# Three matmul groups of a Mamba and FFN layer each issued one block later

## The chip, the cores and the metric
One Trainium2 chip, eight cores. The time is device microseconds of the slowest core. Cores 2b and 2b+1 both run the whole sequence of batch element b; the host takes one half of the rows from each. So every core does the same work, and no core waits for another.

## The reference
The input x is (4, 8192, 1024) float32.
```
x = x + mamba(layernorm(x))
x = x + ffn(layernorm(x))

mamba(x): xn = layernorm(x) * ln_w + ln_b
          xi, z = split(xn @ W_in)            # 1024 -> 2 x 2048
          u = silu(causal_conv4(xi) + conv_b)
          dt_r, B, C = split(u @ W_xproj)     # 2048 -> 64 + 64 + 64
          delta = softplus(dt_r @ W_dt + b_dt)
          h[t] = h[t-1] * exp(delta * A) + delta * u * B   # 64 states
          y = (h . C + u * D) * silu(z)
          return x + y @ W_out
ffn(x):   wg, wu, wd = int weights / 127      # 1024 -> 3072 -> 1024
          return (silu(x @ wg.T) * (x @ wu.T)) @ wd.T
```

## The kernel before
Each core goes through its 8192 rows in 32 chunks of 256 rows (T = 256, two tiles of 128). Once, before the chunks, the weights are converted to bfloat16 and written to scratch in device memory (about 0.9 ms). Each chunk then streams all of them again. A chunk has these stages, one after the other:

1. Layer norm, transposes, and the input projection over 16 blocks of 128 channels: xi matmuls (L393) into psA, convolution, silu, a cast into `ubf_sb` (two halves), and two xdbl matmuls (L431, L434) that accumulate in psC over all blocks.
2. delta for 16 blocks (L466 to L486).
3. The scan over 16 groups of 4 states x 16 blocks (L508 to L615).
4. The output projection over 16 blocks: two transposes of y (L646), y1f (L654), eight z matmuls (L663), silu (L671), the product y1bf (L676), and four output matmuls of 512 columns (L688) that accumulate in psE and psF.
5. Residual, layer norm and transposes (L701 to L759).
6. The FFN over 24 blocks of 128 hidden units: eight gate matmuls (L773) into psB, silu (L780), eight up matmuls (L787) into the same tile psB, the product hh (L795), and four down matmuls (L808) that accumulate in psE and psF.
7. The result (L820) and its store.

Nothing reorders the program: each engine runs its list in the order in which the Python code writes it, and waits on one counting semaphore per engine (PE, ACT, DVE) and one for all loads (LD). All DMAs are issued from SyncE's queue.

A weight load goes into one half of a double buffer, chosen by the block's parity. Its issue waits for the last matmul that read this half, as recorded at that point of the Python code, for instance in the FFN:
```
em.wait("sync", PE, last.get(f"wffn_rd_{par}", 0))   # L763
dma(wg_s[...], wgb[...]); dma(wu_s[...], wub[...])
ldn = dma(wd_s[...], wdb[...])
em.wait("tensor", LD, ldn)                           # L767
```
`wffn_rd_{par}` is set behind the down matmuls (L814), `wout_rd_{par}` behind the output matmuls (L693), `wxi_rd_{par}` behind the xi matmuls (L398). A load is 256 KB; a block has one in the input projection, two in the output projection, three in the FFN.

Two habits of the emitter matter. A wait on LD is raised to the count of all loads issued so far:
```
if sem in DMA_SEMS:
    val = self.cnt[sem]
    self.pend[sem] = max(self.pend[sem], val)
```
And before SyncE issues a further load, it waits until the loads that some engine has been told to wait for have landed (`pend`). A wait that its engine has passed already is not written a second time.

Of the kernel before, what the change touches and what calls it, by code (L numbers as in the profile page):

```python
# [21 lines left out]
T = 256  # L22
TT = T // 128
W = G * (T + 1)
HF = 3072
NHC = 24
EPS = 1e-5
FS = float(1.0 / 127.0)
# [63 lines left out]
def build_nc(nch=L // T, dbg=False):  # L92
# [39 lines left out]
    em = Em()  # L132
    es = contextlib.ExitStack()
    with es:
        sb = lambda name, shape, dt=F32: es.enter_context(nc.sbuf_tensor(name, shape, dt))
        wxp_sb = sb("wxp_sb", [128, NDB * 256], BF16)
# [22 lines left out]
        big1 = sb("big1", [128, DM])  # L159
# [6 lines left out]
        ubf_sb = sb("ubf_sb", [128, 2 * T], BF16)  # L166
# [15 lines left out]
        y1bf_sb = sb("y1bf_sb", [128, T], BF16)  # L182
        x2_sb = sb("x2_sb", [128, TT * DM])
        xn3f_sb = sb("xn3f_sb", [128, TT * KC * 128], BF16)
        sfn_sb = sb("sfn_sb", [128, 256])
        hh_sb = sb("hh_sb", [128, 256], BF16)

        ssp_sb = cvb
        xn3t_sb = xn2tm
# [132 lines left out]
        for c in range(NCH):  # L322
            em.barrier()

            for tt in range(TT):
# [54 lines left out]
                        in_=psT[:, k * 128:(k + 1) * 128], func=AF.Copy))  # L380
                last["xn2fm_wr"] = ev

            for db in range(NDB):
                par = db % 2
                em.wait("sync", PE, last.get(f"wxi_rd_{par}", 0))
# [25 lines left out]
                for k in range(1, 4):  # L411
# [16 lines left out]
                em.wait("tensor", DVE, ub)  # L428
                if db == 0:
                    em.wait("tensor", ACT, last.get("xdbl_ps_rd", 0))  # L430
                em.op("tensor", PE, 1, lambda E, d=db, p=par: E.matmul(  # L431
                    out=psC[:, 0:T], lhsT=wxp_sb[:, d * 256:d * 256 + 128],
                    rhs=ubf_sb[:, p * T:(p + 1) * T], start=(d == 0), stop=False))
                pe_d = em.op("tensor", PE, 1, lambda E, d=db, p=par: E.matmul(  # L434
                    out=psC[:, T:2 * T], lhsT=wxp_sb[:, d * 256 + 128:d * 256 + 256],
                    rhs=ubf_sb[:, p * T:(p + 1) * T], start=False, stop=(d == NDB - 1)))
                last[f"ubf_rd_{par}"] = pe_d
            last["u_wr"] = uu
            xdbl_pe = em.cnt[PE]

# [67 lines left out]
            for grp in range(NGRP):  # L508
# [24 lines left out]
                for db in range(NDB):  # L533
                    par = db % 2
# [93 lines left out]
            if dbg and c == 0:  # L628
                em.wait("sync", DVE, yacc_dve)
                em.op("sync", OUT, 16, lambda E: E.dma_start(  # L630
                    out=dbg_outs["d_yacc"], in_=yacc_sb[:]))

            for db in range(NDB):
                par = db % 2
                em.wait("sync", PE, last.get(f"wout_rd_{par}", 0))
# [26 lines left out]
                for kc in range(KC):  # L662
# [12 lines left out]
                em.wait("vector", PE, last.get("y1bf_rd", 0))  # L675
                y1b = em.op("vector", DVE, 1, lambda E: E.tensor_mul(  # L676
                    out=y1bf_sb[:], in0=y1f_sb[:], in1=sz_sb[:]))
                last["sz_rd"] = y1b
                em.wait("tensor", DVE, y1b)
                em.wait("tensor", LD, lwo)  # L680
                if db == 0:
                    em.wait("tensor", DVE, last.get("om_ps_rd", 0))
                pe_o = 0
                for tt in range(TT):
                    dstp = psE if tt == 0 else psF
                    for half in range(2):
                        pe_o = em.op("tensor", PE, 1, lambda E, d=db, t=tt, hf=half,
                                     ds=dstp, p=par: E.matmul(  # L688
                            out=ds[:, hf * 512:(hf + 1) * 512],
                            lhsT=y1bf_sb[:, t * 128:(t + 1) * 128],  # L690
                            rhs=woutb[:, p * DM + hf * 512:p * DM + (hf + 1) * 512],
                            start=(d == 0), stop=(d == NDB - 1)))
                last[f"wout_rd_{par}"] = pe_o  # L693
                last["y1bf_rd"] = pe_o
                if dbg and c == 0:
                    em.wait("sync", DVE, y1b)
                    last["y1f_dump"] = em.op("sync", OUT, 16, lambda E, d=db: E.dma_start(
                        out=dbg_outs["d_y1"][:, d * T:(d + 1) * T], in_=y1f_sb[:]))
            om_pe = em.cnt[PE]

            for tt in range(TT):  # L701
# [56 lines left out]
                last["xn3_ps_rd"] = ev  # L758
                last["xn3f_wr"] = ev  # L759

            for hc in range(NHC):
                par = hc % 2
                em.wait("sync", PE, last.get(f"wffn_rd_{par}", 0))  # L763
                dma(wg_s[:, hc * 1024:(hc + 1) * 1024], wgb[:, par * 1024:(par + 1) * 1024])
                dma(wu_s[:, hc * 1024:(hc + 1) * 1024], wub[:, par * 1024:(par + 1) * 1024])
                ldn = dma(wd_s[:, hc * DM:(hc + 1) * DM], wdb[:, par * DM:(par + 1) * DM])
                em.wait("tensor", LD, ldn)  # L767
                em.wait("tensor", ACT, last["xn3f_wr"])
                em.wait("tensor", DVE, last.get("g_ps_rd_dve", 0))
                em.wait("tensor", ACT, last.get("g_ps_rd", 0))  # L770
                pe_g = 0
                for kc in range(KC):
                    pe_g = em.op("tensor", PE, 1, lambda E, k=kc, p=par: E.matmul(  # L773
                        out=psB[:, 0:256],
                        lhsT=wgb[:, p * 1024 + k * 128:p * 1024 + (k + 1) * 128],
                        rhs=xn3f_sb[:, k * T:(k + 1) * T],
                        start=(k == 0), stop=(k == KC - 1)))
                em.wait("scalar", PE, pe_g)
                em.wait("scalar", DVE, last.get("sfn_rd", 0))
                sg = em.op("scalar", ACT, 1, lambda E: E.activation(  # L780
                    out=sfn_sb[:], in_=psB[:, 0:256], func=AF.Silu,
                    scale=ko_sb[:, 6:7]))
                last["g_ps_rd"] = sg
                em.wait("tensor", ACT, sg)
                pe_u = 0
                for kc in range(KC):
                    pe_u = em.op("tensor", PE, 1, lambda E, k=kc, p=par: E.matmul(  # L787
                        out=psB[:, 0:256],
                        lhsT=wub[:, p * 1024 + k * 128:p * 1024 + (k + 1) * 128],
                        rhs=xn3f_sb[:, k * T:(k + 1) * T],  # L790
                        start=(k == 0), stop=(k == KC - 1)))
                em.wait("vector", PE, pe_u)
                em.wait("vector", ACT, sg)
                em.wait("vector", PE, last.get("hh_rd", 0))
                hhv = em.op("vector", DVE, 1, lambda E: E.scalar_tensor_tensor(  # L795
                    out=hh_sb[:, 0:256], in0=psB[:, 0:256],
                    scalar=FS, in1=sfn_sb[:], op0=ALU.mult, op1=ALU.mult))
                last["sfn_rd"] = hhv
                last["g_ps_rd_dve"] = hhv
                em.wait("tensor", DVE, hhv)  # L800
                pe_dn = 0
                if hc == 0:
                    em.wait("tensor", DVE, last.get("x3_ffn_rd", 0))
                for tt in range(TT):
                    dstp = psE if tt == 0 else psF
                    for half in range(2):
                        pe_dn = em.op("tensor", PE, 1, lambda E, h=hc, t=tt, hf=half,
                                      ds=dstp, p=par: E.matmul(  # L808
                            out=ds[:, hf * 512:(hf + 1) * 512],
                            lhsT=hh_sb[:, t * 128:(t + 1) * 128],  # L810
                            rhs=wdb[:, p * DM + hf * 512:p * DM + (hf + 1) * 512],
                            start=(h == 0), stop=(h == NHC - 1)))
                last["hh_rd"] = pe_dn
                last[f"wffn_rd_{par}"] = pe_dn  # L814
            ffn_pe = em.cnt[PE]
            for tt in range(TT):
                em.wait("vector", PE, ffn_pe)
# [75 lines left out]
```

How the kernel before makes its waits and increments, by code:

```python
    def replay(self, eng, E, sems):  # L82
        for item in self.q[eng]:
            if item[0] == "W":
                E.wait_ge(sems[item[1]], item[2])
            elif item[0] == "I":
                item[3](E).then_inc(sems[item[1]], item[2])
            else:
                item[1](E)
```

## Time and profile before
| | us |
|---|---|
| median of 3 runs (lowest, highest) | 68419.06 (68404.02, 68423.75) |
| profiled execution, its own time | 68394.54 |
| its span, slowest core (of 68310.2 to 68392.9) | 68392.9 |
| VectorE busy | 45932.8 (67%) |
| TensorE busy, matmuls | 23484.3 (34%) |
| ScalarE busy | 21917.1 (32%) |

The mean granted clock of TensorE is 0.59 of full speed on every core. Busy time of an engine is an average over stages that are limited by different things, so each stage has to be read by itself. In the views, PE is TensorE, DVE VectorE, ACT ScalarE, and SPq the queue of SyncE; an L with a number is a line of the kernel.

### The profile page before, as it was taken

The numbers are of one execution on the slowest core, as the hardware profiler recorded it, in microseconds if no ns is written. First come the engines' busy times: TensorE is split into PE (matmuls) and PEld (weight loads), VectorE is DVE, ScalarE is ACT, GpSimd is POOL, SyncE is SP. The second block draws the span as 40 slices with busy tenths as digits, with TensorE's granted clock in tenths as the row PEclk, the third lists the DMA queues.
The fourth block names the chain that finished last, engine by engine and source line by source line (L and its number), as shares of the span: only waits on it lengthen the run. The fifth ranks groups of instructions, "written<-read, shape, count | busy, mean of one in ns | idle before, by whom it ended". The sixth has DMA issues, their size and how long they took to land.

```text
span 68392.9 us, 471728 instructions; the slowest of 8 cores (68310.2 to 68392.9 us)
## 1 busy us (share of the span) xinstructions
PE 23484.3 (34%) x96840; PEld 14324.5 (21%) x96840; DVE 45932.8 (67%) x47672; ACT 21917.1 (32%) x49093; POOL 0.2 (0%) x4
## 2 busy tenths in 40 slices
PE   1333333333333333333333333333333333333333
PEld 0221222222222222222122222222222222222222
DVE  3677666676666766667766667666676666776667
ACT  1333333333333333333333333333333333333333
POOL 0000000000000000000000000000000000000000
PEclk8555555555555555555555555555555555555556
DMA  2000000000000000000000000000000000000000
GB/s 60 21 17 5 20 21 21 21 1 20 21 21 21 6 16 21 21 21 14 8 20 21 21 19 2 20 21 21 21 3 19 21 21 21 9 12 21 21 21 18
DMA packets 696462, 1239.11 MB, mean 18 GB/s; under 512 B 152082, under 2 KB 156306, under 8 KB 693652
## 3 DMA queue, kind: packets, MB, share of 16 engines
q1 hardware_dynamic: 693652, 1208.93, 5.5%
q8 instruction: 874, 14.32, 0.1%
q14 instruction: 1936, 15.86, 0.1%
HBM read 1141.54 MB, written 67.11 MB: 18 GB/s over the span
## 4 chain that ended last, share of the span: by engine, by line
DVE 61%; PE 19%; issue 8%; ACT 6%; DMA 3%; DVEq 2%; ACTq 0%; SPq 0%
DVE h L576 28%; DVE dbu L561 15%; DVE yacc_sb L609 12%; PE psA L598 8%; DVE dbu L570 2%; PE psE L519 2%; DVEq L85 2%; ACT dec L542 2%; PE psA L663 1%; PE psA L393 1%; DVE cvb L412 1%; DMA wdb<-wd_s 1%; PE psB L787 1%; PE psB L773 1%; ACT bbc_sb L528 1%
## 5 line engine op out<-in xcount | busy, mean ns | idle before, releaser
L598 PE MATMUL psA<-idf_sb,h 128*128 128x128 f32 x32768 | 9481.3, 398 | 35443.5 <-DVE h L576 33939.0
L576 DVE TENSOR_TENSOR_SCAN h<-dec,dbu 128x1028 f32<-128x1028 f32 x8192 | 18842.5, 2300 | 879.4 <-DVE dbu L570 49.3
L542 ACT ACTIVATE dec<-delta_sb,a_sb 128x256 f32<-128x256 f32 x32768 | 16670.7, 509 | 3114.6 <-ACT dec L542 81.1
L598 PEld LDWEIGHTS psA<-idf_sb,h 128*128 128x128 f32 x32768 | 5335.1, 191 | 40115.7 <-issue 40115.7
L561 DVE TENSOR_TENSOR dbu<-du_sb,bbc_sb 128x1024 f32<-128x1024 f32 x8192 | 10040.8, 1226 | 3584.1 <-ACT dec L542 2712.4
L550 ACT ACTIVATE hstate_sb<-h 128x4 f32<-128x4 f32 x8160 | 1698.0, 208 | 23919.8 <-DVE h L576 23875.1
L609 DVE SCALAR_TENSOR_TENSOR yacc_sb<-psA,ctm_sb,yacc_sb 128x512 f32<-128x512 f32 x8192 | 6150.9, 751 | 4139.9 <-PE psA L598 3783.3
L598 PE MATMUL psB<-idf_sb,h 128*128 128x128 f32 x32768 | 7727.5, 382 | 451.6 <-DVE yacc_sb L609 438.2
L609 DVE SCALAR_TENSOR_TENSOR yacc_sb<-psB,ctm_sb,yacc_sb 128x512 f32<-128x512 f32 x8192 | 6150.5, 751 | 928.1 <-DVE yacc_sb L609 41.8
L598 PEld LDWEIGHTS psB<-idf_sb,h 128*128 128x128 f32 x32768 | 5560.1, 201 | 1467.7 <-issue 882.5
L795 DVE SCALAR_TENSOR_TENSOR hh_sb<-psB,sfn_sb 128x256 bf16<-128x256 f32 x768 | 326.3, 425 | 3796.0 <-PE psB L787 3796.0
L528 ACT ACTIVATE bbc_sb<-psE 128x512 f32<-128x512 f32 x1024 | 611.6, 597 | 6775.0 <-PE psE L519 6726.8
L570 DVE COPY dbu<-hstate_sb 128x4 f32<-128x4 f32 x8192 | 1411.0, 172 | 867.3 <-DVE dbu L561 28.8
L780 ACT ACTIVATE sfn_sb<-psB,ko_sb 128x256 f32<-128x256 f32 x768 | 364.2, 474 | 3449.5 <-PE psB L773 3449.1
L408 DVE TENSOR_SCALAR cvb<-xib,convw_sb 128x256 f32<-128x256 f32 x512 | 181.0, 354 | 1888.0 <-ACT xib L403 1888.0
L519 PE MATMUL psE<-row_sb,ones_sb 1*128 1x512 f32 x2048 | 1356.5, 793 | 88.2 <-ACT big L477 88.2
L676 DVE TENSOR_TENSOR y1bf_sb<-y1f_sb,sz_sb 128x256 bf16<-128x256 f32 x512 | 217.8, 425 | 1447.9 <-ACT sz_sb L671 1447.9
L787 PE MATMUL psB<-xn3f_sb,wub 128*128 128x256 bf16 x6144 | 883.6, 292 | 678.5 <-ACT sfn_sb L780 678.5
L654 DVE SCALAR_TENSOR_TENSOR y1f_sb<-u_sb,dvec_sb,psA 128x256 f32<-128x256 f32 x512 | 246.2, 481 | 1282.9 <-PE psA L646 1282.9
L671 ACT ACTIVATE sz_sb<-psA 128x256 f32<-128x256 f32 x512 | 196.6, 384 | 2843.1 <-PE psA L663 2842.8
L663 PE MATMUL psA<-xn2fm,wzbuf 128*128 128x256 bf16 x4096 | 939.4, 407 | 413.4 <-DVE y1f_sb L654 413.4
L482 DVE TENSOR_TENSOR delta_sb<-big,cvb 128x256 f32<-128x256 f32 x512 | 217.8, 425 | 1208.1 <-ACT big L477 1208.1
(102 smaller groups left out, 13268.0 us busy)
## 6 DMA issues: line engine op xcount, KB each, us to landing
wgb<-wg_s SPq DMA_DIRECT2D x768, 256.0 KB
wub<-wu_s SPq DMA_DIRECT2D x768, 256.0 KB
wdb<-wd_s SPq DMA_DIRECT2D x768, 256.0 KB
wstream<-wxi_s SPq DMA_DIRECT2D x512, 256.0 KB
woutb<-wout_s SPq DMA_DIRECT2D x512, 256.0 KB
wzbuf<-wz_s SPq DMA_DIRECT2D x512, 256.0 KB
xt_sb<-x SPq DMA_DIRECT2D x128, 512.0 KB
out<-big SPq DMA_DIRECT2D x64, 512.0 KB, 2.6
```

Of the source, the lines that this page charges most:

```text
L85: E.wait_ge(sems[item[1]], item[2])
L519: pe_b = em.op("tensor", PE, 1, lambda E, hf=half: E.matmul(out=psE[:, hf * 512:(hf + 1) * 512], lhsT=ones1_sb[:], rhs=row_sb[:, hf * 512: ...
L528: ev_b = em.op("scalar", ACT, 1, lambda E, hf=half, bp=bpar: E.activation(out=bbc_sb[:, bp * 1024 + hf * 512:bp * 1024 + (hf + 1) * 512], ...
L542: E.activation(out=dd[:, g * (T + 1) + 1:(g + 1) * (T + 1)], in_=delta_sb[:, d * T:(d + 1) * T], func=AF.Exp, scale=a_sb[:, d * N + n:d * ...
L550: hh=h_sb[phq]: E.activation(out=hstate_sb[:, d * N + g0 * G:d * N + (g0 + 1) * G], in_=hh[:].rearrange("p (g t) -> p g t", g=G)[:, :, T], ...
L561: E.tensor_tensor(out=dp, in0=du_sb[:, d * T:(d + 1) * T].unsqueeze(1).broadcast_to([128, G, T]), in1=bbc_sb[:, bp * 1024:(bp + 1) * 1024] ...
L570: E.tensor_copy(out=dd[:].rearrange("p (g t) -> p g t", g=G)[:, :, 0], in_=hstate_sb[:, d * N + g0 * G:d * N + (g0 + 1) * G]))
L576: E.tensor_tensor_scan(out=hh[:], data0=dd[:], data1=bb[:], initial=0.0, op0=ALU.mult, op1=ALU.add))
L598: lambda E, qq=hqs[q], qi=q, gg=g, t=tt, r=rt: E.matmul(out=r[:, qi * 128:(qi + 1) * 128], lhsT=h_sb[qq][:, gg * (T + 1) + 1 + t * 128: gg ...
L609: E.scalar_tensor_tensor(out=yacc_sb[:, t * DI + qb * 128:t * DI + qb * 128 + 512], in0=r[:, 0:512], scalar=ctm_sb[:, t * N + n:t * N + n ...
L663: pe_z = em.op("tensor", PE, 1, lambda E, k=kc, p=par: E.matmul(out=psA[:, 256:256 + T], lhsT=wzbuf[:, p * 1024 + k * 128:p * 1024 + (k + ...
L787: pe_u = em.op("tensor", PE, 1, lambda E, k=kc, p=par: E.matmul(out=psB[:, 0:256], lhsT=wub[:, p * 1024 + k * 128:p * 1024 + (k + 1) * 128 ...
```

## The change
Three groups of matmuls are no longer issued in their own block's turn but kept as pending and issued in the next block's turn.

- xdbl (L431, L434): issued in block db+1, behind its waits and ahead of its xi matmuls.
- output projection (L688): block db's are issued in block db+1, behind the z matmuls and behind the code of y1bf. `y1bf_sb` gets two halves.
- down (L808): block hc's are issued in block hc+1, behind the up matmuls. `hh_sb` and the silu's result get two halves; the latter now lies in `big1`. Gate and up of even blocks go to psB, of odd blocks to psA.

The records `wout_rd_{par}` and `wffn_rd_{par}`, for which the loads wait, are set where the matmuls are issued, so they move too. The last pending group is issued behind each loop. The work itself is unchanged.

```diff
@@ input projection
+            def flush_xdbl():
+                d, p, ub = last["pending_xdbl"]
+                em.wait("tensor", DVE, ub)
...
+                last[f"ubf_rd_{p}"] = pe_d
...
                 em.wait("tensor", LD, lw)
                 em.wait("tensor", ACT, last["xn2fm_wr"])
                 em.wait("tensor", ACT, last.get("xi_ps_rd", 0))
+                if last.get("pending_xdbl") is not None:
+                    flush_xdbl()
                 pe_x = 0
...
+                last["pending_xdbl"] = (db, par, ub)
@@ output projection
+            def flush_wout():
+                d, p, y1b, lwo = last["pending_wout"]
+                em.wait("tensor", DVE, y1b)
+                em.wait("tensor", LD, lwo)
...
+                last[f"wout_rd_{p}"] = pe_o
+                last[f"y1bf_rd_{p}"] = pe_o
+                last["pending_wout"] = None
...
+                if last.get("pending_wout") is not None:
+                    flush_wout()
+                last["pending_wout"] = (db, par, y1b, lwo)
@@ FFN
+            def flush_down():
+                h, p, hhv = last["pending_down"]
+                em.wait("tensor", DVE, hhv)
...
+                last[f"hh_rd_{p}"] = pe_dn
+                last[f"wffn_rd_{p}"] = pe_dn
+                last["pending_down"] = None
...
-                em.wait("tensor", DVE, last.get("g_ps_rd_dve", 0))
-                em.wait("tensor", ACT, last.get("g_ps_rd", 0))
+                em.wait("tensor", DVE, last.get(f"g_dve_{par}", 0))
+                em.wait("tensor", ACT, last.get(f"g_act_{par}", 0))
+                gu_ps = psB if par == 0 else psA
...
+                if last.get("pending_down") is not None:
+                    flush_down()
                 em.wait("vector", PE, pe_u)
...
+                last["pending_down"] = (hc, par, hhv)
+            flush_down()
```

## Rows read from the trace of the kernel before

**Rows 1.** The page's first line: span and instructions of the slowest core.
```profile
span 68392.9 us, 471728 instructions; the slowest of 8 cores (68310.2 to 68392.9 us)
```

**Rows 2.** Page, part 4: shares of the chain that ended last, by line.
```profile
DVE h L576 28%; DVE dbu L561 15%; DVE yacc_sb L609 12%; PE psA L598 8%; DVE dbu L570 2%; PE psE L519 2%; DVEq L85 2%; ACT dec L542 2%; PE psA L663 1%; PE psA L393 1%; DVE cvb L412 1%; DMA wdb<-wd_s 1%; PE psB L787 1%; PE psB L773 1%; ACT bbc_sb L528 1%
```

**Rows 3.** Waits of SyncE's queue: releaser, us in total, times, longest us.
```profile
SPq L85 <- PE psF L688: 8878.3, 448, 209.9
SPq L85 <- PE psA L393: 3085.7, 448, 13.3
SPq L85 <- PE psF L808: 2958.7, 704, 17.1
```

**Rows 4.** Windows: length; PE, PEld, DVE, ACT, POOL busy; clock; DMA share; GB/s.
```profile
32273.00:32374.00 101.00, 65.31 (x224) 29.86 (x222) 14.50 (x32) 7.43 (x17) 0.00 (x0) 0.51 0.24 78
32396.00:32440.00 44.00, 32.93 (x124) 16.12 (x122) 2.55 (x6) 4.13 (x7) 0.00 (x0) 0.50 0.27 89
32442.00:32520.00 78.00, 48.97 (x328) 29.00 (x328) 7.22 (x17) 7.78 (x17) 0.00 (x0) 1.00 0.50 167
```

**Rows 5.** Chain in the output stage: start us, us, what.
```profile
32272.83 0.42 PE psA L646 x2
...
32275.52 1.28 ACT L671
...
32286.38 0.44 PE psA L646 x2
...
32287.60 1.88 PE psA L663 x8
...
32290.80 1.01 PE psE L688 x2
...
32292.67 0.44 PE psA L646 x2
```

**Rows 6.** Chain in the FFN at half clock.
```profile
30305.18 1.72 PE psB L773 x8
...
30307.71 1.88 PE psB L787 x8
...
30310.39 1.01 PE psE L808 x2
...
30312.26 1.72 PE psB L773 x8
```

**Rows 7.** Timeline in the FFN at full clock: start, us, engine, instruction, idle before.
```profile
30342.88 0.59 PE L808 MATMUL psF<-wdb,hh_sb 128*128 128x512 bf16 x2
...
30343.60 0.32 SPq L204 DMA_DIRECT2D wgb<-wg_s  x1
...
30348.36 1.03 PE L773 MATMUL psB<-xn3f_sb,wgb 128*128 128x256 bf16 x8 [0.29 <-DMA wdb<-wd_s]
...
30350.22 1.03 PE L787 MATMUL psB<-xn3f_sb,wub 128*128 128x256 bf16 x8 [0.82 <-ACT sfn_sb L780]
```

**Rows 8.** Timeline of SyncE's issues where each waits for the landing before it.
```profile
32069.83 0.34 SPq L204 DMA_DIRECT2D woutb<-wout_s  x1
...
32073.12 0.32 SPq L204 DMA_DIRECT2D woutb<-wout_s  x1
...
32382.16 0.33 SPq L204 DMA_DIRECT2D wgb<-wg_s  x1
...
32386.72 0.32 SPq L204 DMA_DIRECT2D wgb<-wg_s  x1
```

**Rows 9.** Timeline of TensorE at the start of an FFN stage.
```profile
32395.65 1.86 PE L773 MATMUL psB<-xn3f_sb,wgb 128*128 128x256 bf16 x8 [3.16 <-ACT xn3f_sb L755]
32399.56 1.86 PE L787 MATMUL psB<-xn3f_sb,wub 128*128 128x256 bf16 x8 [2.05 <-ACT sfn_sb L780]
```

**Rows 10.** Gate matmuls of all chunks, grouped by line: busy us, mean ns.
```profile
L773 PE MATMUL psB<-xn3f_sb,wgb 128*128 128x256 bf16 x6144 | 918.9, 299 | 191.4 <-ACT xn3f_sb L755 102.2 <-DMA wdb<-wd_s 80.2
```

**Rows 11.** Line 773 alone: duration in ns, min/median/max, first and last start.
```profile
L773 PE MATMUL psB<-xn3f_sb,wgb x6144: 269/273/421, 2892.5 to 68380.3; 128*128 128x256 bf16 x199
```

More of the change, by code:

```diff
@@ L381, in build_nc @@
                 last["xn2fm_wr"] = ev
+            last["pending_xdbl"] = None
+            def flush_xdbl():
+                d, p, ub = last["pending_xdbl"]
+                em.wait("tensor", DVE, ub)
+                if d == 0:
+                    em.wait("tensor", ACT, last.get("xdbl_ps_rd", 0))
+                em.op("tensor", PE, 1, lambda E, d=d, p=p: E.matmul(
+                    out=psC[:, 0:T], lhsT=wxp_sb[:, d * 256:d * 256 + 128],
+                    rhs=ubf_sb[:, p * T:(p + 1) * T], start=(d == 0), stop=False))
+                pe_d = em.op("tensor", PE, 1, lambda E, d=d, p=p: E.matmul(
+                    out=psC[:, T:2 * T], lhsT=wxp_sb[:, d * 256 + 128:d * 256 + 256],
+                    rhs=ubf_sb[:, p * T:(p + 1) * T], start=False, stop=(d == NDB - 1)))
+                last[f"ubf_rd_{p}"] = pe_d
+                last["pending_xdbl"] = None
             for db in range(NDB):
@@ L427, in build_nc @@
                     out=ubf_sb[:, p * T:(p + 1) * T], in_=u_sb[:, d * T:(d + 1) * T]))
[L428 to L437, printed above, removed]
+                last["pending_xdbl"] = (db, par, ub)
+            flush_xdbl()
             last["u_wr"] = uu
@@ L631, in build_nc @@
                     out=dbg_outs["d_yacc"], in_=yacc_sb[:]))
+            last["pending_wout"] = None
[3 more added lines that the diff above has]
+                em.wait("tensor", LD, lwo)
+                if d == 0:
+                    em.wait("tensor", DVE, last.get("om_ps_rd", 0))
+                pe_o = 0
+                for tt in range(TT):
+                    dstp = psE if tt == 0 else psF
+                    for half in range(2):
+                        pe_o = em.op("tensor", PE, 1, lambda E, d=d, t=tt, hf=half,
+                                     ds=dstp, p=p: E.matmul(
+                            out=ds[:, hf * 512:(hf + 1) * 512],
+                            lhsT=y1bf_sb[:, p * T + t * 128:p * T + (t + 1) * 128],
+                            rhs=woutb[:, p * DM + hf * 512:p * DM + (hf + 1) * 512],
+                            start=(d == 0), stop=(d == NDB - 1)))
+                last[f"wout_rd_{p}"] = pe_o
+                last[f"y1bf_rd_{p}"] = pe_o
+                last["pending_wout"] = None
             for db in range(NDB):
@@ L674, in build_nc @@
                 em.wait("vector", ACT, szv)
-                em.wait("vector", PE, last.get("y1bf_rd", 0))
-                y1b = em.op("vector", DVE, 1, lambda E: E.tensor_mul(
-                    out=y1bf_sb[:], in0=y1f_sb[:], in1=sz_sb[:]))
+                em.wait("vector", PE, last.get(f"y1bf_rd_{par}", 0))
+                y1b = em.op("vector", DVE, 1, lambda E, p=par: E.tensor_mul(
+                    out=y1bf_sb[:, p * T:(p + 1) * T], in0=y1f_sb[:], in1=sz_sb[:]))
                 last["sz_rd"] = y1b
[L679 to L694, printed above, removed]
+                if last.get("pending_wout") is not None:
+                    flush_wout()
+                last["pending_wout"] = (db, par, y1b, lwo)
                 if dbg and c == 0:
@@ L759, in build_nc @@
                 last["xn3f_wr"] = ev
+            last["pending_down"] = None
+            def flush_down():
+                h, p, hhv = last["pending_down"]
+                em.wait("tensor", DVE, hhv)
+                if h == 0:
+                    em.wait("tensor", DVE, last.get("x3_ffn_rd", 0))
+                pe_dn = 0
+                for tt in range(TT):
+                    dstp = psE if tt == 0 else psF
+                    for half in range(2):
+                        pe_dn = em.op("tensor", PE, 1, lambda E, h=h, t=tt, hf=half,
+                                      ds=dstp, p=p: E.matmul(
+                            out=ds[:, hf * 512:(hf + 1) * 512],
+                            lhsT=hh_sb[:, p * 256 + t * 128:p * 256 + (t + 1) * 128],
+                            rhs=wdb[:, p * DM + hf * 512:p * DM + (hf + 1) * 512],
+                            start=(h == 0), stop=(h == NHC - 1)))
+                last[f"hh_rd_{p}"] = pe_dn
+                last[f"wffn_rd_{p}"] = pe_dn
+                last["pending_down"] = None
             for hc in range(NHC):
@@ L768, in build_nc @@
                 em.wait("tensor", ACT, last["xn3f_wr"])
[L769 to L770 removed]
+                em.wait("tensor", DVE, last.get(f"g_dve_{par}", 0))
+                em.wait("tensor", ACT, last.get(f"g_act_{par}", 0))
+                gu_ps = psB if par == 0 else psA
                 pe_g = 0
                 for kc in range(KC):
[L773 to L774 removed]
+                    pe_g = em.op("tensor", PE, 1, lambda E, k=kc, p=par, gp=gu_ps: E.matmul(
+                        out=gp[:, 0:256],
                         lhsT=wgb[:, p * 1024 + k * 128:p * 1024 + (k + 1) * 128],
@@ L778, in build_nc @@
                 em.wait("scalar", PE, pe_g)
-                em.wait("scalar", DVE, last.get("sfn_rd", 0))
-                sg = em.op("scalar", ACT, 1, lambda E: E.activation(
-                    out=sfn_sb[:], in_=psB[:, 0:256], func=AF.Silu,
+                em.wait("scalar", DVE, last.get(f"sfn_rd_{par}", 0))
+                sg = em.op("scalar", ACT, 1, lambda E, p=par, gp=gu_ps: E.activation(
+                    out=sfn_sb[:, p * 256:(p + 1) * 256],
+                    in_=gp[:, 0:256], func=AF.Silu,
                     scale=ko_sb[:, 6:7]))
-                last["g_ps_rd"] = sg
+                last[f"g_act_{par}"] = sg
                 em.wait("tensor", ACT, sg)
@@ L786, in build_nc @@
                 for kc in range(KC):
-                    pe_u = em.op("tensor", PE, 1, lambda E, k=kc, p=par: E.matmul(
-                        out=psB[:, 0:256],
+                    pe_u = em.op("tensor", PE, 1, lambda E, k=kc, p=par, gp=gu_ps: E.matmul(
+                        out=gp[:, 0:256],
                         lhsT=wub[:, p * 1024 + k * 128:p * 1024 + (k + 1) * 128],
@@ L791, in build_nc @@
                         start=(k == 0), stop=(k == KC - 1)))
+                if last.get("pending_down") is not None:
+                    flush_down()
                 em.wait("vector", PE, pe_u)
                 em.wait("vector", ACT, sg)
[L794 to L814, printed above, removed]
+                em.wait("vector", PE, last.get(f"hh_rd_{par}", 0))
+                hhv = em.op("vector", DVE, 1, lambda E, p=par, gp=gu_ps: E.scalar_tensor_tensor(
+                    out=hh_sb[:, p * 256:(p + 1) * 256],
+                    in0=gp[:, 0:256],
+                    scalar=FS, in1=sfn_sb[:, p * 256:(p + 1) * 256],
+                    op0=ALU.mult, op1=ALU.mult))
+                last[f"sfn_rd_{par}"] = hhv
+                last[f"g_dve_{par}"] = hhv
+                last["pending_down"] = (hc, par, hhv)
+            flush_down()
             ffn_pe = em.cnt[PE]
```

7 lines of the change are left out of this document (4 added, 3 removed).

## The prediction

> **What bounds the kernel now.** I read the page first. The profiled execution spans 68392.9 us on its slowest core [rows 1], 68394.54 us by its own timer; the median of the three runs is 68419.06 us, 24.5 us above. The sum below is made against the profiled execution, and 24.5 us are added at the end. Of the chain that ended last, four lines of the scan stage (L576, L561, L609, L598) hold 63% [rows 2], and the change doesn't touch them. So it can only act on the remaining stages of each of the 32 chunks: input projection, output projection, FFN.
>
> Second view, the waits of SyncE's queue, which issues every weight load. It waited 448 times for an input projection matmul, 448 times for the last output projection matmul (L688) and 704 times for the last down matmul (L808) [rows 3]. 448 is 14 blocks x 32 chunks and 704 is 22 x 32: from the third block on, each weight load is released by the matmuls that used the same half of the double buffer two blocks before. What the reader is to see: the place of L688 and L808 in TensorE's order decides when the next weights are requested.
>
> Third, stages and their clock. In the output stage TensorE is busy 65.31 of 101 us at a granted clock of 0.51; in the FFN 32.93 of the first 44 us at 0.50, then 48.97 of 78 us at 1.00 [rows 4]. Half clock is 1.2 GHz, 1.00 is 2.4 GHz.
>
> Fourth, the chains. One output block takes 6.29 us (32286.38 to 32292.67), strictly in series: y transposes, y1f, z, silu, y1bf, output matmuls [rows 5]. Sixteen blocks and the table load of the first (1.28 us at 32275.52 [rows 5]) make an output stage of 101.9 us. One FFN block at half clock takes 7.08 us from gate to gate (30305.18 to 30312.26) [rows 6]. At full clock 328 matmuls at 20 a block are 16.4 blocks in 78 us, 4.76 us each [rows 4].
>
> **Input projection (xdbl deferred).** The two xdbl matmuls of block db-1 were already directly ahead of block db's xi matmuls in TensorE's order, and they still are. Only their place relative to two waits changes: they now stand behind the wait for weights db. Those weights are requested when the xi matmuls of db-2 are done, as before (the 448 waits on L393 [rows 3]), one whole block ahead. Cost 0. The cover is that block; a single load is half of the pair that lands in 3.29 us [rows 8]. If it were late, the two xdbl matmuls would wait with the xi matmuls, which wait for the same count anyway.
>
> **Output projection (L688 deferred by a block).** New order on TensorE: y(db), z(db), out(db-1). Removed from the path: the stretch from the end of z to the start of the output matmuls, 32287.60+1.88 to 32290.80, 1.32 us [rows 5]; it now lies beside out(db-1), which takes 1.71 us (4 matmuls; 3.59 us for down and gate back to back less 1.88 [rows 5, 6]). Added: SyncE requests the weights of db only after out(db-2), and out(db-2) now stands behind z(db-1). The next thing on TensorE after it is y(db) and then z(db), which waits for exactly these weights; the wait takes the count of all loads issued, both of them. The prefetch distance of one block has gone: the double buffer is in use on both sides until just before the data are wanted.
> From the end of the output matmuls to the start of z: 0.13 us to SyncE's issue (the same step in the FFN, 30342.88+0.59 to 30343.60 [rows 7]), 3.29 us from that issue to SyncE's next one, which waits for this pair's landing (32069.83 to 32073.12 [rows 8]), and some 0.09 us more for TensorE to start after a landing: 3.51 us. y and y1f, 1.22 us (32286.38 to 32287.60 [rows 5]), hide under it. Cycle: 3.51 + 1.88 + 1.71 = 7.10 us instead of 6.29.
> A chunk: y(0) to y(1) about 4.5 us (32272.83 to the table load at 32275.52, its 1.28 us, the silu after it [rows 5]), then 1.22, then z(1) and out(0) 3.59: 9.3. Fourteen cycles of 7.10 are 99.4. out(15) follows, 1.71, its y1bf being ready 1.32 us after z. Sum 110.4 against 101.9: +8.5 us, x32 = +272 us.
>
> **FFN (down deferred by a block, psA and psB in turn).** Removed: the product hh, 30307.71+1.88 to 30310.39, 0.80 us a block [rows 6]. The second PSUM tile removes nothing more: up(hc) overwrites the tile of gate(hc) and still waits for the silu. Writing silu's result into big1 costs nothing: big1 is idle in this stage. Added: TensorE's order is gate(hc-1), up(hc-1), down(hc-2), gate(hc). SyncE requests the three loads of hc only once down(hc-2) is finished, and gate(hc) comes next on TensorE and waits for all three. So the whole landing time of 768 KB stands open, 22 times a chunk, with nothing on TensorE beside it. Queued behind this gate are the silu, up, hh, and everything else of the stage.
> The landing: at the start of the stage, three loads and SyncE's wait for them take 4.56 us (32382.16 to 32386.72 [rows 8]). Where TensorE already caught up with them at full clock, the end of down to the start of gate was 4.89 us (30343.47 to 30348.36, released by the DMA [rows 7]). I take 0.13 + 4.56 + 0.09 = 4.78 us, since the requests will be sparser than there; as the upper bound I keep 0.4 us more than that, for loads that meet those of other cores.
> Half clock: gate to up is 1.88 + 0.81 (30306.90 to 30307.71) = 2.69, up and down back to back 3.59 [rows 6]. Cycle 4.78 + 2.69 + 3.59 = 11.06 us. Full clock: gate to up 1.86 (30348.36 to 30350.22 [rows 7]), up and down about 1.90: cycle 8.54 us.
> Which clock? No row shows this pattern. Full clock came in the FFN only after the 44 us of TensorE being busy 75% of the time; the output stage with 65% stayed at 0.51 [rows 4]. In the new cycle it is busy 5.4 of 11.06 us, 49%. It is nearer to the output stage, so I take half clock for all of the FFN.
> The Trainium skill, TensorE: Matmul & The Clock Gate, section on HAM oscillation, describes this case: a DMA wait between bursts of matmuls sends the clock back to half in every tile. By that rule the sum is the one made here; without it, it is the full-clock rival below. No row of before shows it.
> A chunk at half clock: gate(0) to up(0) 3.91 with its table load (32395.65 to 32399.56 [rows 9]), up(0) 1.71, gate(1) to up(1) 2.69, up(1) and down(0) 3.59: 11.9. Then 22 x 11.06 = 243.3, then down(23), 1.71: 256.9 us. Before, the clock rises at another point in each chunk. Over all of them the mean gate matmul is 299 ns [rows 10], between 269 at full clock (the least of this line) and 421 at half (its most) [rows 11], so a fifth of the blocks run at half: 0.2 x 7.08 + 0.8 x 4.76 = 5.22 us, x24 = 125.3 us. Difference +131.6 us a chunk, x32 = +4211 us.
> The Trainium skill, DMA: Bandwidth & Descriptors, section on the anatomy of one DMA, gives about 2.0 us plus the bytes over 436 GB/s (for another issuing path). For 786 KB that is an estimate of 3.8 us against 4.56 measured here, for 524 KB 3.2 against 3.29. By the page the total would be some 570 us less; the measured durations decide.
>
> **Sum.** 68394.5 + 272 + 4211 = 72877.5, plus 24.5: 72,900 us, 6.6% slower.
>
> **The rivals.**
> *Hidden loads (the other side).* If the loads were in time, for instance because they are released by another event than L688 and L808, the output cycle would be 1.22 + 3.59 = 4.81: 4.5 + 15 x 4.81 + 1.71 = 78.4, -23.5 us a chunk. The FFN would save 0.80 at half clock, and at full clock reach the loads' own pace of some 4.6: 0.2 x 0.80 + 0.8 x 0.16 = 0.29, x24 = -7. Together -970 us: 67,450. The change begins to pay where the stretch from the deferred matmuls to z is under 2.7 us (3.51 - 7.10 + 6.29), and from down to gate under 0.8 us. For it speaks only that the waits for weights are rare today; against it the counts 448 and 704 [rows 3] and the landing of 3.3 and 4.6 us [rows 8].
> *Full clock in the FFN.* 22 x 8.54 + 11.9 + 0.9 = 200.7, +75.4 us a chunk, 2413 in all, and 272 in the output stage: 71,100. For it: this stage reaches it now. Against it: the wait of nearly 5 us in each block.
> *Full clock in part.* Up and down stand back to back for 3.59 us, longer than any burst of the output stage. If the clock rose within them, some 0.85 us of a cycle would go, 600 us in all: 72,300.
> *Slower landing.* All eight cores now wait for the same memory; with 0.4 us more in the FFN and 0.3 in the output stage: 282 + 134 us more, 73,320.
> *No effect.* The landing just covers what the deferral saves: a matter of chance between these, 68,420.
>
> **How the numbers follow.** Chances: forecast 0.73, part of the clock 0.09, slower landing 0.07, full clock 0.06, hidden loads 0.04, no effect 0.01. The range goes from the part-clock case, 72,300, to the slower landing, 73,350; it leaves out full clock, hidden loads and no effect, 0.11, and some tails. A change of 0.2%, 137 us, is about what this measurement can tell from none. Faster 0.04, same 0.01, slower 0.95.
>
> **What would show it.** After the change: the wait for the DMA of wdb ahead of the gate matmuls, now rare, becomes 700 waits of nearly 5 us, and one of z on wzbuf of about 2.3 us appears 448 times; SyncE's issues are 11 us apart in the FFN and 7.1 in the output stage; the gate matmuls' mean rises from 299 to near 421 ns; the 448 waits of SyncE on L393 keep their 3086 us [rows 3]. A mean near 270 ns would mean full clock; issues less than 7 us apart in the FFN would mean that I misread the order.

## The result, and the profile after

The changed kernel takes 72762.3 us (median of 8 runs, 72743.2 to 72789.99), the kernel before 68411.75 us in the same comparison (8 runs). The ratio is 1.0636, 95% interval 1.0625 to 1.0648: 4350 us slower. The forecast was 72,900 us with a range of 72,300 to 73,350.

The page of the changed kernel: its first line, the chain by engine and by line, and the first line of part 1.

```profile
span 72740.0 us, 471216 instructions; the slowest of 8 cores (72640.7 to 72740.0 us)
...
PE 24748.1 (34%) x96840; PEld 14980.7 (21%) x96840; DVE 45932.1 (63%) x47672; ACT 21915.6 (30%) x49093; POOL 0.2 (0%) x4
...
DVE 57%; PE 20%; issue 8%; DMA 7%; ACT 6%; DVEq 1%; SPq 1%; ACTq 0%
DVE h L587 26%; DVE dbu L572 14%; DVE yacc_sb L620 12%; PE psA L609 8%; DMA wdb<-wd_s 4%; DVE dbu L581 2%; DMA wzbuf<-wz_s 2%; PE psE L530 2%; ACT dec L553 1%; DVEq L85 1%; PE psA L411 1%; PE psA L696 1%; DVE cvb L430 1%; PE psB L816 1%; PE psB L831 1%
```

VectorE and ScalarE did what they did before. New in the chain are two transfers, wdb with 4% and wzbuf with 2%; before, wdb had 1% and wzbuf was not among the lines shown [rows 2]. TensorE's busy time rose from 23484.3 to 24748.1 us with the same 96840 matmuls: they ran at half clock more often.

The waits on TensorE, by releaser (us in total, times, longest), and those of SyncE's queue that answer to [rows 3]:

```profile
PE psB L816 <- DMA wdb<-wd_s: 1670.1, 352, 5.2
PE psA L816 <- DMA wdb<-wd_s: 1665.6, 352, 5.6
PE psA L696 <- DMA wzbuf<-wz_s: 1517.4, 448, 5.2
```
```profile
SPq L85 <- PE psF L657: 9273.7, 448, 213.6
SPq L85 <- PE psF L794: 7036.6, 704, 20.3
SPq L85 <- PE psA L411: 3085.4, 448, 13.3
```

The counts are the ones to look at. The gate matmuls waited 352 + 352 = 704 times for the weights, 4.74 us each; SyncE waited 704 times for the down matmuls (L794 now). Each engine waits for the other once a block, and that is what an exposed load looks like: TensorE can't go on without the data, and SyncE couldn't ask for them earlier. z waited 448 times, 3.39 us each.

One block of the FFN on the chain (start us, us, what):

```profile
2921.63 0.32 SPq L204
...
2921.99 0.43 SPq L204
...
2922.47 3.59 DMA wdb<-wd_s
2926.06 0.14 issue
2926.20 1.88 PE psB L816 x8
...
2928.27 0.48 ACT big L823
...
2928.89 1.86 PE psB L831 x8
2930.75 0.85 PE psE L794 x2
2931.61 0.87 PE psF L794 x2
...
2932.58 0.32 SPq L204
```

The issue of the loads, their landing, gate, silu, up and down stand one behind the other, with nothing beside the landing. The product hh is gone from the chain, as the change meant it. From issue to issue it is 10.95 us; a block at half clock took 7.08 us before [rows 6].

The gate matmuls, grouped by line and form, and z in the same view (busy us, mean ns, idle before):

```profile
L816 PE MATMUL psA<-xn3f_sb,wgb 128*128 128x256 bf16 x3072 | 717.8, 414 | 1665.6 <-DMA wdb<-wd_s 1665.6
L816 PE MATMUL psB<-xn3f_sb,wgb 128*128 128x256 bf16 x3072 | 715.9, 413 | 1771.2 <-DMA wdb<-wd_s 1670.1 <-ACT xn3f_sb L776 101.1
...
L696 PE MATMUL psA<-xn2fm,wzbuf 128*128 128x256 bf16 x4096 | 861.8, 382 | 1568.8 <-DMA wzbuf<-wz_s 1517.4 <-DVE y1f_sb L687 51.4
```

299 ns [rows 10] have become 413 and 414, close to the 421 of half clock [rows 11]. z went the other way. The same line of the kernel before, and the window over 85 us of the changed kernel's output stage (length, busy PE, PEld, DVE, ACT, POOL, clock, DMA share, GB/s):

```profile
L663 PE MATMUL psA<-xn2fm,wzbuf 128*128 128x256 bf16 x4096 | 939.4, 407 | 413.4 <-DVE y1f_sb L654 413.4
```
```profile
2775.00:2860.00 85.00, 43.92 (x168) 23.17 (x168) 10.87 (x24) 4.61 (x12) 0.00 (x0) 0.68 0.23 75
```

From 407 ns z fell to 382, and the granted clock of this stage rose from 0.51 [rows 4] to 0.68: a part of its matmuls ran at full clock.

Measured from a stage's first matmul to its last, as the mean of the 32 chunks on the profiled core, the output stage grew from 101.7 to 109.6 us (252 us in all) and the FFN from 125.6 to 253.2 us (4085 us in all). Nearly all of the 4350 us lie in the FFN.

### The profile page after: what moved, and what is told of

Same layout as the page of the kernel before. It is cut to its first block, busy times and chain, and to the rows that moved or that the text cites. A ratio compares the mean times of both kernels' runs of the same rounds, so it can differ in the third digit from the quotient of the medians.

```text
span 72740.0 us, 471216 instructions; the slowest of 8 cores (72640.7 to 72740.0 us)
## 1 busy us (share of the span) xinstructions
PE 24748.1 (34%) x96840; PEld 14980.7 (21%) x96840; DVE 45932.1 (63%) x47672; ACT 21915.6 (30%) x49093; POOL 0.2 (0%) x4
## 4 chain that ended last, share of the span: by engine, by line
DVE 57%; PE 20%; issue 8%; DMA 7%; ACT 6%; DVEq 1%; SPq 1%; ACTq 0%
DVE h L587 26%; DVE dbu L572 14%; DVE yacc_sb L620 12%; PE psA L609 8%; DMA wdb<-wd_s 4%; DVE dbu L581 2%; DMA wzbuf<-wz_s 2%; PE psE L530 2%; ACT dec L553 1%; DVEq L85 1%; PE psA L411 1%; PE psA L696 1%; DVE cvb L430 1%; PE psB L816 1%; PE psB L831 1%
## 5 line engine op out<-in xcount | busy, mean ns | idle before, releaser
L841 DVE SCALAR_TENSOR_TENSOR hh_sb<-psB,big 128x256 bf16<-128x256 f32 x384 | 163.1, 425 | 4035.9 <-PE psB L831 3592.9
L841 DVE SCALAR_TENSOR_TENSOR hh_sb<-psA,big 128x256 bf16<-128x256 f32 x384 | 163.1, 425 | 3814.5 <-PE psA L831 3676.6
L823 ACT ACTIVATE big<-psA,ko_sb 128x256 f32<-128x256 f32 x384 | 182.1, 474 | 3806.7 <-PE psA L816 3806.7
L816 PE MATMUL psB<-xn3f_sb,wgb 128*128 128x256 bf16 x3072 | 715.9, 413 | 1771.2 <-DMA wdb<-wd_s 1670.1
L823 ACT ACTIVATE big<-psB,ko_sb 128x256 f32<-128x256 f32 x384 | 182.1, 474 | 3672.6 <-PE psB L816 3672.2
L816 PE MATMUL psA<-xn3f_sb,wgb 128*128 128x256 bf16 x3072 | 717.8, 414 | 1665.6 <-DMA wdb<-wd_s 1665.6
```

Source lines behind the costliest of these rows:

```text
L816: pe_g = em.op("tensor", PE, 1, lambda E, k=kc, p=par, gp=gu_ps: E.matmul(out=gp[:, 0:256], lhsT=wgb[:, p * 1024 + k * 128:p * 1024 + (k + ...
```

## The experiments

Eleven more kernels ran, and the changed one once more, in three groups, each group on one chip with runs of the kernel before in it. Stage lengths are measured as above. The ratios are to those. Lines are named as in the code quoted above, numbers in the profiles are each kernel's own.

**1 to 3: each part alone.** The edit is one of the three parts of the diff, applied to the kernel before.

> The kernel before with only the xdbl matmuls deferred. Theory (TensorE's order is the same as before, only the place of two waits moves): no change, within 0.1% of before, about 68,410 us, and SyncE's 448 waits on the xi matmuls stay near 3086 us. Rival (the xdbl matmuls now stand behind the wait for the next weights and are late): the input stage grows, 512 blocks by whatever the load lacks, 0.2% or more in all.

Measured: 68421.92 us, ratio 0.9999 (0.9990 to 1.0008), and SyncE's 448 waits on the xi matmuls sum to the same:

```profile
SPq L85 <- PE psA L411: 3082.9, 448, 13.2
```

The first part does nothing.

> The kernel before with only the output matmuls deferred. Theory (the loads of block db wait for the output matmuls of db-2, which now stand right ahead of y(db) and z(db)): 448 waits of z for the load, +250 to +280 us, about 68,670 us, +0.4%. Rival (loads hidden, silu and y1bf overlapped): -750 us, 67,660.

Measured: 68869.29 us, ratio 1.0063 (1.0048 to 1.0078), +444 us with some 100 us either way; more than the expected 250 to 280. SyncE's issues of the first chunk, first and last of 14:

```profile
2768.99 0.32 SPq L204 DMA_DIRECT2D woutb<-wout_s  x1
...
2861.50 0.32 SPq L204 DMA_DIRECT2D woutb<-wout_s  x1
```

That is 92.51 us for 13 blocks, 7.12 a block, against 7.10 in the forecast. Over all chunks it is 7.22 a block, and the stage grew from 101.7 to 111.8 us: 323 us in all. The rest of the excess lies elsewhere: in the FFN, whose code is that of before, the gate matmuls' mean was 309 ns instead of 299.

```profile
L783 PE MATMUL psB<-xn3f_sb,wgb 128*128 128x256 bf16 x6144 | 962.9, 309 | 201.6 <-ACT xn3f_sb L765 102.0 <-DMA wdb<-wd_s 91.4
```

By the forecast's own working, 10 of 152 ns are 6.6% more blocks at half clock, each 2.32 us longer: 3.7 us a chunk, 117 us in all. Measured, the FFN took 129.8 us a chunk against 125.6, 134 us in all. Why the clock rises later there wasn't tested.

> The kernel before with only the down matmuls deferred, psA and psB in turn, silu's result in big1. Theory: 704 waits of gate for the load, 4.6 to 4.8 us each; the FFN goes from 126 to 253 us a chunk: +4080 us, 72,490, +6.0%. If parts are independent, e1, e2 and e3 add up to the whole change (+4350). Rival (the change's cost lies in the two parts acting together, in contention for the DMA engines or the clock): this part alone clearly under +3900.

Measured: 72518.71 us, ratio 1.0596 (1.0580 to 1.0612), +4093 us, with the FFN at 252.6 us a chunk. The expectation holds: the down matmuls carry nearly all of the cost. The three parts sum to some 4530 us and the whole change costs 4350; the difference is within what the intervals allow, and the 117 to 134 us of clock just named can't be lost in the whole change, whose FFN is at half clock anyway.

**4 and 11: one PSUM tile, and the order of waits.**

```diff
-                em.wait("tensor", DVE, last.get(f"g_dve_{par}", 0))
-                em.wait("tensor", ACT, last.get(f"g_act_{par}", 0))
-                gu_ps = psB if par == 0 else psA
+                em.wait("tensor", DVE, last.get(f"g_dve_{1 - par}", 0))
+                em.wait("tensor", ACT, last.get(f"g_act_{1 - par}", 0))
+                gu_ps = psB
```

> The changed kernel, but gate and up always in psB; the next gate matmuls wait for hh of the block before, as in the kernel before. Theory: hh(hc-1) is ready 0.8 us after up(hc-1), under the 4.8 us stall, so nothing changes: 72,760 us within 0.1%. Rival (alternating psA and psB does something, good or bad): a change of over 0.2%.

Measured: 72999.36 us, ratio 1.0667 (1.0649 to 1.0685), about 0.3% slower than the changed kernel's 1.0636. The expectation of no change failed, and the rival's change of over 0.2% came true. hh is indeed ready in time. The chain shows something else:

```profile
3008.43 3.71 DMA wdb<-wd_s
3012.14 0.25 issue
3012.38 1.88 PE psB L816 x8
```

Gate starts 0.25 us after the landing, where the changed kernel's starts after 0.14. With one tile, TensorE has one more wait to go through behind the one for the load: the wait for VectorE's hh of the block before. It was met long ago, but the engine comes to it only when the load has landed. The edit's other line, for ScalarE, adds no wait, since the up matmuls of the block before have already waited for that silu; the text of the next expectation counts it as a second one, wrongly. In the changed kernel both lines refer to the block before the last, have been passed already, and are not written at all; it waits for hh of the block before only ahead of the down matmuls. The follow-up moves the wait for the load behind the one for hh:

```diff
-                em.wait("tensor", LD, ldn)
                 em.wait("tensor", ACT, last["xn3f_wr"])
                 em.wait("tensor", DVE, last.get(f"g_dve_{1 - par}", 0))
                 em.wait("tensor", ACT, last.get(f"g_act_{1 - par}", 0))
+                em.wait("tensor", LD, ldn)
```

> The one-tile kernel, with TensorE's wait for the loads behind its two waits for VectorE and ScalarE instead of ahead of them. Theory (there, gate began 0.25 us after the landing, in the changed kernel 0.14 us, because two waits that were met long ago still had to be gone through behind the one for the load): 0.11 us less in each of 704 blocks and a little from the clock, the ratio falls from 1.0667 to 1.064 to 1.0655. Rival (the tile itself costs, by a conflict in psB): unchanged at 1.0667.

Measured: 72883.53 us, ratio 1.0649 (1.0631 to 1.0666), and the gap is back at 0.14 us:

```profile
3008.03 3.29 DMA wdb<-wd_s
3011.32 0.14 issue
3011.45 1.88 PE psB L816 x8
```

The gap's cause is shown, since only the order of two waits was changed. Gate's waits over the whole run, one tile first, then the follow-up:

```profile
PE psB L816 <- DMA wdb<-wd_s: 3426.3, 704, 5.6
```
```profile
PE psB L816 <- DMA wdb<-wd_s: 3323.0, 704, 5.7
```

That is 103 us less, of the some 120 that lie between the two ratios. So the order of the waits is worth about 0.15%. The ratios alone don't show it, as their intervals overlap, and that it is the whole of the 0.3% is not shown. The changed kernel has the same pattern in its output stage, where z waits for the load and then for y1f, met long ago: z starts 0.25 us after the landing (2777.07 to 2777.32), and in the last kernel below, where the wait for y1f is gone, after 0.14.

> The changed kernel once more, on the chip of this group of runs, to see how far its ratio to before depends on the chip: 1.0636 before; expected within 0.001 of it. If it comes out near 1.066, the difference of the one-tile kernel (1.0667) was the chip's.

Measured: 72824.74 us, ratio 1.0641 (1.0625 to 1.0657). The chip is no explanation for the ratio of the one-tile kernel.

**5 and 6: no loads in the FFN.** In the changed kernel and in the kernel before, the three loads are issued for the first two blocks of a chunk only; the FFN multiplies with those weights 24 times.

```diff
-                dma(wg_s...); dma(wu_s...); ldn = dma(wd_s...)
+                if hc < 2:
+                    dma(wg_s...); dma(wu_s...); ldn = dma(wd_s...)
```

> The changed kernel without the FFN's weight loads from the third block of a chunk on; gate, up and down take the weights of the first two blocks again, so the FFN's result is another, with the same work on the engines. Theory (the stall is all that the deferral of down costs, and without it the deferral saves hh and the wait for it): FFN of some 95 to 105 us a chunk; with the output stage still stalled, about 67,950 us. Rival (deferral costs something else): FFN above the 123 of the next kernel.

> The kernel before with the same loads left out and the same weights used again, so its FFN result is another too. Theory (loads there are hidden at half clock and lack 0.2 us a block at full clock): FFN of 121 to 123 us a chunk against 125.6, -80 to -150 us, 68,300. The difference of the two kernels' FFN is what deferring the down matmuls is worth with loads out of the way: some 20 us a chunk, 650 us in all.

Measured: the changed kernel without the loads 67691.89 us, ratio 0.9890 (0.9875 to 0.9905); the kernel before without them 68242.59 us, ratio 0.9972 (0.9963 to 0.9982). Leaving the loads out takes 0.3% from the kernel before and 7.5 points from the changed one. With the loads out of the way the deferral is a gain: two successive up matmuls are 3.60 us apart, where a block of before at full clock took 4.76 [rows 4]; and the changed kernel's output stage, left as it is, still loses its part (111.9 us a chunk). The FFN takes 91.9 us a chunk in the one and 121.7 in the other, so the deferral is worth 29.8 us a chunk, 950 in all, where 20 and 650 were expected; a part of it is the clock, as the gate matmuls' mean of 284 and 288 ns in the one and 301 in the other tells. Both kernels came out faster than expected, the changed one by some 260 us, the kernel before by some 60.

```profile
2952.39 1.03 PE L832 MATMUL psB<-xn3f_sb,wub 128*128 128x256 bf16 x8 [0.83 <-ACT big L824]
...
2955.99 1.03 PE L832 MATMUL psA<-xn3f_sb,wub 128*128 128x256 bf16 x8 [0.83 <-ACT big L824]
```

**7: the clock by itself.** Behind the down matmuls of the changed kernel:

```diff
+                for f in range(20):
+                    em.op("tensor", PE, 1, lambda E: E.matmul(
+                        out=psC[:, 0:512], lhsT=idb_sb[:], rhs=xn3f_sb[:, 0:512],
+                        start=True, stop=True))
```

> The changed kernel with 20 additional matmuls of 512 columns behind each block's down matmuls; they multiply an identity with xn3f_sb into psC, which nobody reads in the FFN. They fill most of the stall ahead of the next gate. Theory (the stall is the load's and costs what it costs; on top of it the change keeps the FFN at half clock): TensorE reaches full clock, the gate matmuls' mean falls from 413 to near 275 ns, the fillers take about 4.3 us of the 4.8, the cycle goes from 10.9 to 8.6 us: -1500 us against the changed kernel, 71,250. Rival (the clock is only a symptom and gives nothing back): 72,760 or slower.

Measured: 71429.0 us, ratio 1.0436 (1.0420 to 1.0451): 15,360 added matmuls make the kernel 2.0 points faster. The window over 180 us of an FFN (length, busy PE, PEld, DVE, ACT, POOL, clock, DMA share, GB/s), and one block of it in the timeline:

```profile
2920.00:3100.00 180.00, 152.06 (x842) 79.26 (x841) 8.92 (x21) 9.94 (x21) 0.00 (x0) 1.00 0.30 92
```
```profile
3010.62 4.48 PE L803 MATMUL psC<-xn3f_sb,idb_sb 128*128 128x512 bf16 x20
3015.61 1.03 PE L820 MATMUL psA<-xn3f_sb,wgb 128*128 128x256 bf16 x8 [0.51 <-DMA wdb<-wd_s]
3017.47 1.03 PE L835 MATMUL psA<-xn3f_sb,wub 128*128 128x256 bf16 x8 [0.82 <-ACT big L827]
```

The clock is 1.00 throughout, and the load is still waited for, 0.51 us behind the fillers. The rival, a clock that gives nothing back, is out. The gain is some 130 us under the expected 1500: the 20 fillers behind a chunk's last down matmuls, where no stall was left to fill, stand on the chain with 4.33 us, 139 us in all. The FFN itself fell from 253.2 to 203.7 us a chunk. So of the 4350 us, some 1400 or a little more are the clock's, given up through the stall, and the rest is the stall itself. That the clock stayed low for want of work in the stall is shown with it.

**8 to 10: the deferral with the loads released in time.** Gate and up weights are free after the up matmuls of hc-2, z weights after z of db-2. Only the down and output weights are held by deferred matmuls. The edit to the changed kernel, for the FFN; the output stage likewise:

```diff
-                em.wait("sync", PE, last.get(f"wffn_rd_{par}", 0))
-                dma(wg_s...); dma(wu_s...); ldn = dma(wd_s...)
+                em.wait("sync", PE, last.get(f"wgu_rd_{par}", 0))   # set behind up
+                dma(wg_s...); ldn = dma(wu_s...)
...
                 if last.get("pending_down") is not None:
                     flush_down()                                # waits on LDB
+                em.wait("sync", PE, last.get(f"wffn_rd_{par}", 0))
+                lwd = dmab(wd_s...)                             # counts on LDB
```

> The changed kernel with the loads split by who reads them: gate and up weights are released by the up matmuls of hc-2 and z weights by z of db-2, on the one semaphore; down weights and output weights are released by the deferred matmuls, on a semaphore of their own for which only those matmuls wait, and are issued behind them. All deferrals stay. Theory (only the place of the release costs): the stalls go, the output stage falls to some 79 us a chunk, the FFN below 115: about 67,100 us, -1.9% against before. Rival (the deferrals themselves cost): it stays above 68,410.

Measured: 66487.22 us, ratio 0.9714 (0.9698 to 0.9730). Faster than before by 2.9% where the change was slower by 6.4%, with every deferral kept. The waits for weights:

```profile
PE psA L819 <- DMA wub<-wu_s: 236.2, 308, 3.1
PE psB L819 <- DMA wub<-wu_s: 169.2, 255, 2.4
PE psA L696 <- DMA wzbuf<-wz_s: 163.3, 133, 2.9
```

4853 us of TensorE's waiting have become 569. It beat the expectation by 600 us, since the clock rose in the output stage as well, 0.90 in this window against 0.51 in [rows 4]; the stage took 55.5 us a chunk, where 79 were expected, and the FFN 111.1:

```profile
2770.00:2820.00 50.00, 33.60 (x197) 20.45 (x198) 17.35 (x33) 6.11 (x14) 0.00 (x0) 0.90 0.36 111
```

> As the split kernel, and the down matmuls of hc-1 stand between gate and up of hc, so that they cover the silu. Theory: TensorE has no gap left in the FFN, 3.4 us a block at half clock rising to full; then the loads set the pace, at some 4 us a block: another -200 to -500 us against the split kernel. Rival (the loads set the pace there already): the same within 0.2%.

```diff
+                if last.get("pending_down") is not None:
+                    flush_down()              # now between gate and up
                 em.wait("scalar", PE, pe_g)
```

Measured: 66069.45 us, ratio 0.9654 (0.9639 to 0.9668), 418 us less than the split kernel, as expected. The FFN took 99.1 us a chunk.

> As the order kernel, and z goes into psB and doesn't wait for y1f any more. Theory: the output block falls from 4.8 us to 3.9 at half clock, to the loads' pace of 3.3 to 3.6 if the clock rises: -500 to -650 us against the order kernel, near 66,300. Rival (two loads a block can't keep up): less than -300.

```diff
-                em.wait("tensor", DVE, y1v)
-                        out=psA[:, 256:256 + T],
+                        out=psB[:, 0:T],
```

Measured: 66003.36 us, ratio 0.9642 (0.9628 to 0.9657). Only 66 us less, and the intervals of the two ratios overlap. The forecast of this step failed and its rival holds: the loads set the pace.

```profile
PE psB L695 <- DMA wzbuf<-wz_s: 379.9, 402, 2.7
```

z waited for its weights 402 times, where in the split kernel it was 133. The chain in the output stage says what pace that is (start us, us, what):

```profile
2777.70 3.38 DMA wzbuf<-wz_s
...
2781.14 2.82 DMA wzbuf<-wz_s
...
2784.03 2.96 DMA wzbuf<-wz_s
```

Each load of z's weights is issued some 0.07 us after the one before has landed: SyncE waits for that landing before it issues a further load on the same semaphore, which is the emitter's second habit, so one landing time of about 3 us is a block. The DMA engines' share was 0.59 over 2770 to 2805 us, so they weren't full. Whether the kernel gains by lifting this wait wasn't tried. Of the three the order kernel is the one to keep; the third step isn't worth its edit.

## Why the prediction was right

*The input projection costs nothing.* Right, by the first experiment (0.9999).

*The place of L688 and L808 in TensorE's order decides when weights are requested.* Right. It is shown from three sides: the 704 and 448 waits, the no-load pair, and the split kernel, which moves the release and nothing of the work.

*The stall of the FFN, 4.78 us.* 4.74 on the mean of 704 waits; on the chain above it is 0.32 us of issue from 2921.63 on to gate at 2926.20, 4.57, plus the 0.12 ahead of it. The cycle was 10.96 us in the first chunk (2899.85 to 3009.41 for ten issues of wgb, the two rows below) and 10.92 on the mean of all chunks, against 11.06. 0.14 x 704 = 99 us are most of the 130 by which the sum was too high. Only 0.04 of the 0.14 is the stall; the larger part is up and down, back to back 3.50 us instead of 3.59. The rival of a slower landing is thereby out for the FFN; its premise, that the cores get in each other's way at the memory, was tested by no run.

```profile
2899.85 0.32 SPq L204 DMA_DIRECT2D wgb<-wg_s  x1
...
3009.41 0.32 SPq L204 DMA_DIRECT2D wgb<-wg_s  x1
```

*The output stage, +272 us.* It measured +252 in the whole change and +323 alone; alone the part cost 444 us, with an effect on the next stage's clock that the forecast didn't have. The cycle of 7.10 came out (7.07 on the mean, 7.22 alone), but by luck: two of its terms were off by 0.2 to 0.3 us each, in opposite directions. From the output matmuls to z it was 3.74 us instead of 3.51, of which 0.16 is the step from landing to z, 0.25 instead of 0.09, since the wait for y1f stands behind the one for the load. And z and the output matmuls together took 3.31 us instead of 3.59, z alone 1.69 instead of 1.88, since the clock rose in part of the blocks, 0.68 against 0.51. The forecast had said that up and down, back to back for 3.59 us, are longer than any burst of the output stage; but in the new order z and the output matmuls stand back to back for just as long. So the rival of full clock in part came true where it wasn't looked for, and made up for the longer way to z. The wait of z was told as about 2.3 us and measured 3.39: mostly, I had taken the whole time of y and y1f off the stall, but only y is TensorE's; y1f runs on VectorE while TensorE is already idle. The cycle isn't touched by that.

*Half clock in the FFN.* Right for the matmuls: 413 and 414 ns. This was the most uncertain step, and it is worth 1400 us, as the fillers show; the full-clock rival was priced at 71,100, and the kernel with the fillers measured 71,429. The reason given for it, TensorE's busy share, is weak: the output stage of before was busy for 65% at a clock of 0.51 [rows 4], that of the split kernel for 67% (33.60 of 50 us) at 0.90. So the choice was right with some luck. By the Trainium skill, TensorE: Matmul & The Clock Gate, section on HAM oscillation, a DMA wait between bursts brings the clock down; the trace agrees, with full clock over 78 us of the FFN before [rows 4] and 413 ns after.

*The fixed cost of a load by DMA: Bandwidth & Descriptors (the Trainium skill), anatomy of one DMA.* The estimate of 3.8 us for three loads, worked out from this page's fixed 2.0 us and 436 GB/s, stands against 2921.63 to 2926.06, 4.43 us here. The measured row, 4.56, was the better one to sum by.

*Hidden loads, the rival on the other side.* It was given 67,450 us. The kernel that makes it true came to 66,487 and, in the better order, 66,069. Some three quarters of what the rival lacked lie in the output stage, 55.5 us a chunk instead of 78.4, because it took the clock there as fixed at half; the rest is the FFN, 111.1 us, for which the rival's working gives 118.

## What to carry to other kernels

Deferring a consumer by one block in a double-buffered loop uses up the prefetch distance, unless the buffers are released by their true last reader. Before such a change, list for each buffer who reads it last in the new order and what stands on the waiting engine between that and the next use; if it is nothing, the whole landing time is paid every block. Tie each load's release to its own reader rather than to the block's last one, and the same deferral pays.

## What was not expected of the hardware

A wait that was met long ago still costs when it stands behind the wait that came last: one of them put 0.11 us between landing and matmul (0.25 against 0.14 us), in each of 704 blocks of the one-tile kernel. On an engine whose time counts, the wait for the latest event should be the last one.

The mean granted clock of a stretch is not the clock of its matmuls. In the changed kernel's FFN this window has 0.66, while all of its gate and up matmuls ran at half clock, in 1.87 and 1.86 us for eight:

```profile
2921.00:2932.00 11.00, 5.48 (x22) 2.66 (x20) 0.42 (x1) 0.47 (x1) 0.00 (x0) 0.66 0.22 73
```
```profile
2926.20 1.87 PE L816 MATMUL psB<-xn3f_sb,wgb 128*128 128x256 bf16 x8 [4.69 <-DMA wdb<-wd_s]
...
2928.89 1.86 PE L831 MATMUL psB<-xn3f_sb,wub 128*128 128x256 bf16 x8 [0.82 <-ACT big L823]
```

The full clock was granted during the stall, when there was nothing to run at it. The stall and then the gate matmuls, each in a window of its own (length, busy PE, PEld, DVE, ACT, POOL, clock, DMA share, GB/s):

```profile
2921.50:2926.20 4.70, 0.01 (x2) 0.03 (x2) 0.00 (x0) 0.00 (x0) 0.00 (x0) 0.83 0.50 167
2926.20:2928.10 1.90, 1.86 (x8) 1.01 (x8) 0.00 (x0) 0.00 (x0) 0.00 (x0) 0.50 0.03 9
```

The durations of the matmuls tell the clock that counts.
